# Attention by pairs of batches in a decoder kernel: small TensorE pieces, row sums by a 0/1 pattern, normalised output

### Which function is being tuned?

```python
# per batch b and head h, q and k and v are [64, 8]
s = q @ k.T * scale + bias        # [64, 64]
p = exp(s - max(s)) / sum(exp(s - max(s)))
o[:, 8*h:8*h+8] = p @ v
```

### What was edited?

An attention step takes two batches. Queries are copied as they are; keys are spread over 4 masked copies instead of 8, and the scores are made in pieces of 32 rows by 64 columns of TensorE, four row groups one after the other in the program. Two score tiles of 1024 columns take the place of four of 512. Outside of A3 the exponentials are transposed and multiplied with the values unnormalised; the values are stored in blocks of 32 columns (zeros around the 8 columns of each head) and multiplied in pieces of 128 rows by 32 columns, and a constant 0/1 pattern multiplied in the same way makes the row sums, beside the output in the same bank. VectorE divides the 128x128 output. The row sum, the reciprocal and GpSimd's multiplication remain in A3 alone. The two halves of an attention's pairs and the places of all fills are renumbered; between A0 and X0, inside A2, and between A3 and X3 the list of pairs has empty places (three, one and three).

```diff
     def attend(items, fills):
-        while n < len(items) + 3 or n <= max(fills, default=0):
...
+        at = lambda i: items[i] if 0 <= i < len(items) else None
+        while n < len(items) + 5 or n <= max(fills, default=0):
+            if at(n - 4):
+                out.append(("val",) + at(n - 4))
+            if at(n - 5) and at(n - 5)[0] == A3:
+                out.append(("o3", at(n - 5)[1]))
+            if at(n - 3):
+                out.append(("turn",) + at(n - 3))
+            if at(n):
+                out.append(("S",) + at(n))
+            cur, prev = at(n - 1), at(n - 2)
+            prev = prev if prev and prev[0] == A3 else None
             if cur or prev:
                 out.append(("soft", cur, prev))
...
+            if at(n - 4) and at(n - 4)[0] != A3:
+                out.append(("norm",) + at(n - 4))
             out.extend(fills.get(n, []))
...
-    attend([(A0, b) for b in range(B)] + [(X0, b) for b in range(B)], fills)
+    attend([(A0, p) for p in range(PAIRS)] + [None] * 3 + [(X0, p) for p in range(PAIRS)], fills)
...
-        score = [ps(f"score{i}") for i in range(4)]
+        score = [ps(f"score{i}", 1024) for i in range(2)]
...
+            def scores(a, p):
...
-                m = mm(bk[:, :], qbd[:, b, :], km[:, :, b * S:(b + 1) * S], True, a == A2)
-                if a == A0:
-                    m = mm(bk[:, :], Hc("identb"), spread(Hc("causal"), [[0, HH], [1, S]]), False, True)
-                if a == X0:
-                    for i in range(3):
-                        m = mm(bk[:, :], Hc("identb"), relh[:, i, :], False, i == 2)
...
+                for r2 in range(2):
+                    o = bk[:, 512 * r2:512 * r2 + 512]
+                    if a == A0:
+                        mm(o, Hc("identb"), spread(Hc("causal"), [[0, 8], [1, S]]), True, False)
+                    if a == X0:
+                        for i in range(3):
+                            mm(o, Hc("identb"), spread(relh[:, i, 256 * r2:], [[0, 2], [1, 256]]), i == 0, False)
...
+                for bi in range(2):
+                    b = 2 * p + bi
+                    for r in range(4):
+                        o = 512 * (r % 2) + 256 * bi
+                        hh = r // 2
+                        m = mm(bk[64 * hh:64 * hh + 64, o:o + 256], qs[32 * r:32 * r + 32, b * S:(b + 1) * S],
+                               km[32 * r:32 * r + 32, 0:KH, b * S:(b + 1) * S], a == A2, a == A2 or bi == 1)
...
-                    for j in range(4):
-                        m = mm(tb[:, 0:P], vb[:, b, j * P:(j + 1) * P], pt[:, j * P:(j + 1) * P], j == 0, j == 3)
...
+                u = new(("val", a, p))
...
+                for bi in range(2):
+                    b = 2 * p + bi
+                    pe.wait_ge(copied, 2 * nth("turn", a, p) + bi + 1)
+                    for jj in range(2):
+                        for c in range(4):
+                            hh, j, o = c // 2, 2 * (c % 2) + jj, 256 * b + 32 * (2 * c + jj)
+                            mm(u[32 * c:32 * c + 32, S * bi:S * bi + S], vs[:, o:o + 32],
+                               pT[:, bi, j * P + S * hh:j * P + S * hh + S], jj == 0, jj == 1)
+                for jj in range(2):
+                    for c in range(4):
+                        hh, j = c // 2, 2 * (c % 2) + jj
+                        m = mm(u[32 * c:32 * c + 32, P:2 * P], sumb[:, 32 * jj:32 * jj + 32],
+                               pT[:, :, j * P + S * hh:j * P + S * hh + S], jj == 0, jj == 1)
+                m.then_inc(unit_full, 1)
...
+            def normalize(a, p):
+                key, g = ("val", a, p), nth("turn", a, p)
+                full(dve, key)
+                if g and ORDER[g - 1][0] != A3:
+                    read(dve, ("val",) + ORDER[g - 1])
+                link(v.reciprocal(rcb[:, :], bank(key)[:, P:2 * P]))
+                done(v.tensor_tensor(oT[:, P * p:P * p + P], bank(key)[:, 0:P], rcb[:, :], ALU.mult), key)
```

More of the change, by code:

```diff
@@ L50 @@
 HH = HEADS // 2
+KH = 4
 E = 8
@@ L107 @@
 FROM_Y = (7, 10)
-CUT1, CUT2 = 12, 6
+CUT1, CUT2 = 15, 8
+PAIRS = B // 2
+HP = PAIRS // 2
 PLACES = {
[L114 to L126, removed]
+    "A0 input, half 1": [0, 0],
+    "A0 queries keys values, half 1": [1, 1, 2],
+    "taps, bias, low rank": [3, 3, 4, 5],
+    "M1 first weights": [6],
+    "X0 keys 0": [4, 5],
+    "A0 output, X0 queries 0": [7, 7, 8, 9, 10],
+    "X0 values 0": [8],
+    "X0 keys 1": [8, 9],
+    "A0 output, X0 queries 1": [11, 12, 13, 13, 14],
+    "X0 values 1": [12],
+    "small L0 L1, half 0": [18, 19, 20, 21, 22, 23, 23, 24, 25, 26, 27, 28, 30, 30, 31, 32, 33, 34, 35, 36, 37],
+    "M1 first splits": [22, 23, 25],
+    "small L0 L1, half 1 begins": [22, 23, 24, 25, 27, 28, 29, 30, 31, 32, 33, 34, 35, 36, 37],
     "M1 gates, half 0": [1],
-    "small L0 L1, half 1 goes on": [3, 4, 5, 6, 7, 8, 10, 10, 11, 12, 13],
+    "small L0 L1, half 1 goes on": [3, 4, 5, 6, 7, 8, 9, 10],
     "padding mask": [5],
@@ L142 @@
     "A3 input, quarter 1": [16, 16, 17, 17, 17, 17, 18, 18, 18, 19, 19, 19, 20, 20],
[1 row of a table removed]
[L144 to L157, removed]
[1 row of a table added]
+    "key mask": [0],
+    "A3 input, quarter 2": [1, 1, 1, 2, 2, 2, 2, 2, 3, 3, 3, 3, 3, 3],
+    "A3 input, quarter 3": [3, 3, 3, 3, 4, 4, 4, 4, 4, 5, 5, 5, 5, 5],
+    "X3 clear values 0": [6],
+    "A3 output, X3 input, half 0": [8, 8, 9, 9, 10, 10],
+    "X3 clear values 1": [8],
+    "A3 output, X3 input, half 1": [12, 12, 13, 13, 14, 14],
+    "last norm, half 0": [18, 19, 20, 21, 22],
+    "last gates 0": [22],
+    "last norm, half 1": [23, 23],
+    "last pair 2": [24],
+    "last pair 3": [25],
+    "last pair 4": [26],
+    "last sums": [27],
 }
@@ L266, in make_schedule @@
     place(fills, "small L2, half 1 begins", small2(1)[:CUT2])
-    attend([(A2, b) for b in range(B)], fills)
+    attend([(A2, p) for p in range(HP)] + [None] + [(A2, p) for p in range(HP, PAIRS)], fills)
     fills = {}
@@ L286, in make_schedule @@
         n = 8 * c
-        place(fills, f"X3 clear values {c}", [[("zero_v", c, 0)], [("zero_v", c, 1)]])
+        place(fills, f"X3 clear values {c}", [[("zero_v", c)]])
         place(fills, f"A3 output, X3 input, half {c}", [*ln(12, c), [("bias", 12, c), ("k", X3, c)], [("q", X3, c), ("spread", X3, c)], [("v", X3, c)]])
@@ L301, in make_schedule @@
     place(fills, "last sums", [turn3(3) + down3(3) + [("add3", 3)]])
-    attend([(A3, b) for b in range(B)] + [(X3, b) for b in range(B)], fills)
+    attend([(A3, p) for p in range(PAIRS)] + [None] * 3 + [(X3, p) for p in range(PAIRS)], fills)
     return out
@@ L311 @@
     _seen[_step[0]] = NTH[_step] + 1
+ORDER = [_step[1:] for _step in SCHEDULE if _step[0] == "turn"]
 def nth(*step):
@@ L379, in bass_decoder_kernel @@
         oT = sb("oT", [P, T])
-        qbd = sb("qbd", [P, B, P])
+        qs = sb("qs", [P, T])
         km = sb("km", [P, HH, T])
         vb = sb("vb", [P, B, 512])
-        pr = sb("pr", [P, 4, 512])
+        vs = vb[:, 0:HB, :].rearrange("p b n -> p (b n)")
+        pw = sb("pw", [P, 3, 1024])
+        pr = pw[:, 0:2, :].rearrange("p s (r n) -> p (s r) n", r=2)
         pT = sb("pT", [P, 2, 512])
-        qf, p1, p1T, ycv = km[:, 0, :], km[:, 1, :], km[:, 2, :], km[:, 3, :]
+        rcb = sb("rcb", [P, P])
+        hm4 = sb("hm4", [P, KH])
+        sumb = sb("sumb", [P, 64])
+        qf, p1, p1T, ycv = km[:, 4, :], km[:, 5, :], km[:, 6, :], km[:, 7, :]
         sg = pT
@@ L402, in bass_decoder_kernel @@
         mhalf = sb("mhalf", [P, HT])
-        wf3 = km[:, 6:8, :].rearrange("p a b -> p (a b)")[:, 0:3 * F3]
+        wf3 = km[:, 0:2, :].rearrange("p a b -> p (a b)")[:, 0:3 * F3]
         rstd = sb("rstd", [P, TILES])
-        mx = sb("mx", [P, 4, 8])
-        sm = sb("sm", [P, 4, 8])
-        rc = sb("rc", [P, 4, 8])
+        mx = sb("mx", [P, 4, 16])
+        sm = sb("sm", [P, 4, 16])
+        rc = sb("rc", [P, 4, 16])
         a4, a50 = moe1[0:4, 3072:3200], moe1[0:50, 3200:3328]
@@ L493, in bass_decoder_kernel @@
         unit = {}
-        use = {}
+        use, release = {}, {}
         def full(eng, key):
@@ L529, in value_parts @@
             for b2 in range(2):
[L530 to L535, removed]
+                for jl in range(2):
+                    for jj in range(2):
+                        src = bank(key)[64 * b2:64 * b2 + 64, 16 * jj + 8 * jl:]
+                        dst = vs[64 * jl:64 * jl + 64, 256 * (HB * c + b2) + 32 * jj + 8 * (2 * jj + jl):]
+                        yield (spread(dst, [[2 * 256, HT], [64, 4], [1, DH]]),
+                               spread(src, [[P, HT], [32, 4], [1, DH]]))
         def value_parts3(key, G, i, h):
@@ L563, in new @@
                 return ub[n % 2]
+            tenant, left = [None] * 2, [0] * 2
             def take(key):
@@ L569, in take @@
                 if n >= 2:
-                    pe.wait_ge(turn_free[n % 2], n // 2)
+                    pe.wait_ge(*release[tenant[n % 2]])
```

(168 more changed lines are left out.)

100 lines of the change are left out of this document (43 added, 57 removed), and 8 rows, old and new, of the table PLACES.

### What did one profiled run look like?

The page is one execution under the profiler, slowest core; times in us unless marked ns, Lnnn a source line. Parts: engine busy times, 40 slices in busy tenths (PEclk is TensorE's granted clock), DMA queues, the critical chain, the costliest instruction groups (busy, mean ns, idle before and its releaser), DMA issues. The chain is left out here.

```text
span 776.9 us, 11592 instructions
## 1 busy us (share of the span) xinstructions
PE 629.1 (81%) x4252; PEld 480.4 (62%) x4260; DVE 524.3 (67%) x1291; ACT 353.3 (45%) x734; POOL 244.8 (32%) x178
## 2 busy tenths in 40 slices
PE   3777999765999978766999989797987869878644
PEld 1345666544787755554888867676875648646422
DVE  6577776758768587655783474858559696486565
ACT  3545664422434537543343335253264434554436
POOL 5112343410233222341222235353136355232200
PEclk9989999866999999977999999999999899999865
DMA  9001000000122120010122314250022400000000
GB/s 344 15 8 75 0 1 1 1 1 1 51 72 81 42 109 1 0 41 0 43 82 82 116 46 110 82 141 9 1 62 51 100 9 3 1 1 1 0 0 28
DMA packets 17294, 35.24 MB, mean 45 GB/s; under 512 B 1747, under 2 KB 12118, under 8 KB 16982
## 3 DMA queue, kind: packets, MB, share of 16 engines
q1 hardware_dynamic: 17238, 34.50, 15.1%
HBM read 25.58 MB, written 0.52 MB: 34 GB/s over the span
## 5 line engine op out<-in xcount | busy, mean ns | idle before, releaser
L574 PE MATMUL score<-parts 128*128 128x512 f32 x576 | 159.8, 415 | 10.7 <-DVE pr L1185 6.2
L1496 POOL TENSOR_TENSOR pr<-pr,rc 128x512 f32<-128x512 f32 x80 | 83.5, 1044 | 195.8 <-DVE rc L927 195.8
L1418 ACT ACTIVATE pT<-score 128x512 f32<-128x512 f32 x96 | 57.0, 597 | 147.3 <-PE score L574 145.6
L574 PEld LDWEIGHTS score<-parts 128*128 128x128 f32 x576 | 104.6, 195 | 30.8 <-DVE pr L1185 6.0
L1185 DVE TENSOR_TENSOR pr<-score,pT 128x512 f32<-128x512 f32 x96 | 65.8, 689 | 84.6 <-ACT pT L1418 84.4
L1512 POOL TENSOR_TENSOR parts<-moe,parts 128x512 fp32r<-128x512 f32 (+1 forms) x32 | 59.8, 1870 | 173.2 <-ACT parts L1406 173.2
L574 PEld LDWEIGHTS ptb<-pT,vb 128*128 128x128 f32 (+1 forms) x768 | 78.5, 183 | 47.0 <-ACT pT L1341 35.4
L574 PEld LDWEIGHTS ptb<-moe,pr 128*128 128x128 f32 x768 | 100.6, 195 | 7.8 <-issue 2.4
L574 PE MATMUL ptb<-pT,vb 128*128 128x128 f32 (+1 forms) x768 | 87.8, 274 | 19.8 <-ACT pT L1341 19.6
L574 PE MATMUL ptb<-moe,pr 128*128 128x128 f32 x768 | 102.5, 279 | 0.0
L1346 ACT ACTIVATE pr<-pr 128x512 f32<-128x512 f32 x80 | 50.3, 629 | 103.5 <-DVE pr L932 103.4
(11 more groups left out here) (203 smaller groups left out, 939.1 us busy)
## 6 DMA issues: line engine op xcount, KB each, us to landing
moe<-in_w SPq DMA_DIRECT2D x16, 768.0 KB, 4.4
vb<-km SPq DMA_DIRECT2D x64, 128.0 KB, 2.4
moe<-in_w SPq DMA_DIRECT2D x16, 384.0 KB, 3.4
moe<-in_w3qkv SPq DMA_DIRECT2D x1, 1536.0 KB, 6.4
sB<-in_packB SPq DMA_DIRECT2D x1, 1024.5 KB, 9.0
sA<-in_packA SPq DMA_DIRECT2D x1, 899.5 KB, 5.0
km<-in_wf SPq DMA_DIRECT2D x1, 768.0 KB, 4.4
x<-in_x SPq DMA_DIRECT2D x2, 256.0 KB, 4.2
```

Of the source, the lines that this page charges most:

```text
L574: return nc.tensor.matmul(o, l, r, start=first, stop=last, **kw)
L1418: a_.activation(sg[:, k % 2, :], score[2 * (k % 2)][:, :], ACT.Silu).then_inc(silued, 1)
L1496: p_.tensor_tensor(p3, p3, spread(rc[:, g % 4, :], [[1, 8], [0, S]]), ALU.mult).then_inc(normed, 1)
```

### What were the times without the change?

| what | before |
|---|---|
| time, median of 3 | 777.26 us (777.1 to 783.34) |
| span of the profiled execution | 776.9 us |
| TensorE matmul busy | 629.1 us (81%) |
| TensorE weight load busy | 480.4 us (62%) |
| VectorE busy | 524.3 us (67%) |
| ScalarE busy | 353.3 us (45%) |
| GpSimd busy | 244.8 us (32%) |
| mean granted TensorE clock | 0.919 |

### Faster or slower?

| | before | after |
|---|---|---|
| time, median | 777.18 us | 747.14 us |
| span of the profiled execution | 776.9 us | 741.7 us |
| TensorE matmul busy | 629.1 us | 580.1 us |
| VectorE busy | 524.3 us | 497.1 us |
| ScalarE busy | 353.3 us | 305.5 us |

The account below looks back on a forecast made before the run. The prediction took TensorE to bound the attention stages, VectorE next. From 777 us it took off 45 us of TensorE's saving and added 10 us given back, for 742 us, range 712 to 785.

Parts of the forecast that it names:

- the size of TensorE's saving: Attention pairs outside A3: scores, values and sums take 2.7 us for 4.1, gaining 1.4 us for each of 32 pairs, 45 us.
- small pieces overlap: TensorE in attention pairs: scores about 1.0 us if four row groups work side by side, values 1.15, sums 0.5.
- The strongest way to the other side: Values and sums: column pieces may not overlap, 4.2 us for 2.1, about 810 us; chance 0.20 of slower by over 1%.
- TensorE bounds these attention stages: X0, A2, X3: TensorE is the limit, busy 57 of 65, 53 of 67, 64 of 80 us; VectorE next, 47, 48, 50.
- the removal of the row sums: Attentions outside A3: VectorE sheds 0.69 us of row sums a batch, in exchange for a division of 128x128.
- no other engine takes over: Changed attentions: VectorE sheds row sums for a division and GpSimd leaves the chain, so neither should become the limit.
- what is given back: Empty places between attentions and longer pair steps, where fills wait for twice the work, cost about 10 us in all.
- the prediction had it unchanged: Attention A3: it keeps its passes and its time.

### Why the prediction came out right, with half of the mechanism missing

**The main cause.** The attentions had two limits of nearly the same length, and the change lightened both. In X0 before, with no fill between, TensorE started a batch's scores 2.84 us after the last one's, 5.7 us for two batches:

```profile
105.49 1.02 PE L574 MATMUL score<-km,qbd 128*128 128x512 f32 x2
...
108.33 1.02 PE L574 MATMUL score<-km,qbd 128*128 128x512 f32 x2
```

The ring of VectorE and ScalarE (subtract the maximum, exponentiate, sum the rows, take the next maximum, which in VectorE's order stands behind that sum) took 2.71 us a batch at its shortest, 5.4 for two. With the fills a step of X0 took 3.7 us on average (55.7 us for 15). In the attentions without X0's bias the ring was the longer of the two: A2, 54.8 us from its first to its last subtraction, took 52.1 with three of four value pieces left out and 49.9 with the normalisation left out. After the change TensorE needs 4.36 us for a pair of X0, and the row sums have left the ring. Taking TensorE's work away alone (three of four value pieces left out in the old kernel) brought 777.8 us down to 763.9; taking the normalisation away alone brought it to 763.9 as well; both at once brought 773.8 us, on another chip, down to 732.1, more than the sum. With the old normalisation put back into the changed kernel the time was 776.8 us, as before the change.

**Right: the size of TensorE's saving.** The prediction took 2.7 us for a pair's scores, values and sums, and a gain of 1.4 us a pair. Measured in X0 were 1.09 + 0.65 + 0.62 = 2.36 us, and from one pair to the next 5.7 - 4.36 = 1.3 us less. The busy time of TensorE fell by 49 us over the kernel; 45 were forecast.

**Right: small pieces overlap.** The strongest way to the other side, that the four column pieces do not overlap and cost 4.2 us a pair, about 810 us, did not happen: 32 passes of the values took 0.65 us and 16 of the sums 0.62 us. (Its 810 us is 777 + 32 x 1.1 = 812, without the 10 us of gaps that the sentence counts in.) By the profile, which models the ends of passes, a pass of the scores lasts 0.416 us on average, and 16 of them take 1.09 us, so several are under way at once. The Trainium skill, TensorEngine Tiling (Array Packing), section Tiling Modes, says that different tiles can load weights and multiply in parallel; the trace agrees.

**Wrong: "TensorE bounds these attention stages", VectorE next.** This was read from busy shares: in X0 57 of 65 us against 47. VectorE's share is lower because it idles inside its ring (0.69 us of a turn of 2.71), waiting for the exponential of the batch whose sum it takes before the next maximum. Idle time inside a ring is no slack. So the removal of the row sums, booked in the prediction as work off an engine with room to spare, was a condition of the gain: with the sums put back, but without GpSimd's multiplication, the changed kernel took 770.5 us, against 773.8 for the kernel before on the same chip, with a turn of 4.74 us against TensorE's 4.36. What of it is VectorE's added work and what its waiting place in the order was not separated.

**Wrong in part: no other engine takes over.** The prediction gave the division no price. It takes 0.95 + 0.29 us a pair, against 2 x (0.69 + 0.19) us of sums and reciprocals that went. Pairs of X0 and X3 still go at TensorE's pace, with VectorE idle for 0.69 and 0.60 us of a pair's 4.36 and 3.60. In A2, which has no bias, pairs go at VectorE's: its rows between two subtractions, 3.58 us apart, follow with no gap over 0.03 us, and in the two pairs from 289.95 us on it is busy 7.02 of 7.16 us, TensorE 5.91.

```profile
289.95 1.22 DVE L984 TENSOR_TENSOR pw<-score,mx 128x1024 f32<-128x1024 f32 x1
291.10 0.95 DVE L993 RECIPROCAL rcb<-unit 128x128 f32<-128x128 f32 x1
292.08 0.29 DVE L994 TENSOR_TENSOR oT<-unit,rcb 128x128 f32<-128x128 f32 x1
292.28 1.22 DVE L975 TENSOR_REDUCE mx<-score 128x16 f32<-128x1024 f32 x1
293.53 1.22 DVE L984 TENSOR_TENSOR pw<-score,mx 128x1024 f32<-128x1024 f32 x1
```

**Not borne out term by term: what comes out of the attentions and what is given back.** The prediction had 45 us gained and 10 given back. By the starts of the subtractions the five attentions became 110 us shorter, and the stretches around and between them 75 us longer. These are not the prediction's two terms: with the old normalisation put back into the changed kernel, which is then as slow as the kernel before, the attentions are still 79 us shorter and the stretches 74 us longer, so most of both comes with the pairs, their pieces and their places, and cancels. Three of the stretches make up most of the 75:

- From X0 to the first expert layer, +18 us. The serial chain of small layers that begins with the output of X0's first half is about as long as before: its addition to the residual starts at 126.4 us before and 110.8 after, the first product of the experts at 191.7 and 175.0, that is 65.3 and 64.2 us later. In the kernels of the six experiments it is 58.9 to 67.1 us. The last subtraction of X0 came 34.7 us earlier, but the expert layer only 16.7: the rest of X0's second half lay beside that chain already.
- From A3 to X3, +22 us, behind an A3 that is 9 us shorter (the prediction had it unchanged): here the list has three empty places, but TensorE is not empty in them. It is busy 22.67 of the 25 us from 639 to 664, with A3's last transposes, values and outputs, the projections for X3 and X3's first scores; before, X3's first subtraction followed A3's last after 2.7 us, so that such work lay beside the steps.
- From A2 to the second expert layer, +13 us, behind an A2 that is 22 us shorter; by its place and its steps this is the same as behind X0, though its chain was not measured by itself.

That the forecast (742 us) came within 5 us of the 747 is in part luck. Its 45 us were counted for TensorE's saving alone, and a cut of TensorE's work alone, two thirds as large by busy time, gave 14 us; the rest came because the same change took the row sums out of the ring. That pairs and the new order are not needed for a gain of this size is shown: the old kernel with both limits lightened reached 0.947 of the time before, the changed kernel 0.964. How much of that difference, some 13 us, is the new order, and how much the work that the change pays for and that run leaves out, stays open.

The rows in the traces that begin and end the chain after X0, first before, then after (start us, duration us, instruction; a count of two is two products in one row):

```profile
126.41 0.69 DVE L911 TENSOR_TENSOR x<-unit,x 128x512 f32<-128x512 f32 x1 [3.75 <-PE unit L574]
...
191.73 1.29 DVE L1185 TENSOR_TENSOR pr<-score,pT 128x512 f32<-128x512 f32 x2 [1.18 <-ACT pT L1418]
```

```profile
110.80 0.69 DVE L962 TENSOR_TENSOR x<-unit,x 128x512 f32<-128x512 f32 x1 [1.75 <-PE unit L595]
...
174.98 0.69 DVE L1251 TENSOR_TENSOR pw<-score,pT 128x512 f32<-128x512 f32 x1 [1.63 <-ACT pT L1481]
```

### What carries over to other kernels?

Before an engine with the highest busy share is called the limit, time one turn of every ring in which another engine waits for its own result to come back (here subtract, exponentiate, sum, next maximum): a ring with idle time inside can be just as long, and then a cut of one side alone gives only a part, here about half. Sum a step's gain only up to where the next serial chain starts, here the output of an attention's first half, and price what the new order leaves empty between stages from the steps that it moves.

### What did the runs show of the hardware that was not expected?

- A reciprocal costs VectorE far more than a multiplication. The 128x128 reciprocal from the bank of TensorE's results took 951 ns, the multiplication of the same size 291 ns, and the reciprocal of 128x16 in the run with the sums put back 0.24 us; from these two an estimate is (0.95 - 0.24) / 112 columns = 6.3 ns a column, though the two read from different places. The 32 divisions cost 30.4 + 9.3 us of VectorE, in the groups of the kernel after:

```profile
L993 DVE RECIPROCAL rcb<-unit 128x128 f32<-128x128 f32 x32 | 30.4, 951 | 7.8 <-PE unit L595 7.6 <-DVE q L1313 0.2
...
L994 DVE TENSOR_TENSOR oT<-unit,rcb 128x128 f32<-128x128 f32 x32 | 9.3, 291 | 1.1
```

  The Trainium skill, VectorE: DVE Perf Modes, section "First, the fixed hardware budget", says that Reciprocal runs as an iterative divide with a repeat count of 8; the trace shows the longer time, 951 ns against 291, but not how it comes about.
- The order in which pieces for different row and column groups are issued made no difference: two pieces of one row group in a row took 1.11 us for a pair's 16 passes, four groups in turn 1.09 us.
